# Smaller packets for the bulk loads and earlier transposes of gathered rows in a DLRM tower on eight cores

## The edit

Each of the five loads of W is cut into pieces of at most 512 columns (2 KB a partition, 256 KB in all), which all count on the semaphore of their part. Each broadcast of ids, 4 KB a partition, is issued as two halves of 2 KB. The transpose of a gathered group moves from between the two multiplies of duo FIRST - 1 to ahead of both multiplies of duo FIRST - 2. The gathers themselves stay as they were, one in flight.

```diff
+PIECE = 512
...
         def load_wide(queue, g):
-            queue.dma_start(wide[:, g % WIDE_RING, :], pick_ids[g:g + 1, :].to_broadcast([128, SLOTS * PER_CORE])).then_inc(wide_in[g], 16)
+            for half in (slice(0, 2 * PER_CORE), slice(2 * PER_CORE, None)):
+                queue.dma_start(wide[:, g % WIDE_RING, half], pick_ids[g:g + 1, half].to_broadcast([128, 2 * PER_CORE]))\
+                     .then_inc(wide_in[g], 16)
...
             def load_w(i):
-                sp.dma_start(w_sb[:, W_CUTS[i]:W_CUTS[i + 1]], w_pairs[:, W_CUTS[i]:W_CUTS[i + 1]]).then_inc(w_in[i], 16)
+                for at in range(W_CUTS[i], W_CUTS[i + 1], PIECE):
+                    part = slice(at, min(at + PIECE, W_CUTS[i + 1]))
+                    sp.dma_start(w_sb[:, part], w_pairs[:, part]).then_inc(w_in[i], 16)
...
-                act.wait_ge(wide_in[g], 16)
+                act.wait_ge(wide_in[g], 32)
...
-                dve.wait_ge(wide_in[g], 16)
+                dve.wait_ge(wide_in[g], 32)
...
                     if at == d:
                         hots(*b)
+                for s in GATHER_S:
+                    if FIRST[s] == d + 2:
+                        cols(s)
                 multiply(d, 0)
-
-                for s in GATHER_S:
-                    if FIRST[s] == d + 1:
-                        cols(s)
                 multiply(d, 1)
...
                     if at == W_START[2 * d]:
-                        pe.wait_ge(w_in[i], 16)
+                        pe.wait_ge(w_in[i], 16 * len(range(at, W_CUTS[i + 1], PIECE)))
```

## What the kernel has to compute

```python
e = jnp.stack([tbl_0[ids[:, 0]], ..., tbl_39[ids[:, 39]]], axis=1)      # 2048 x 40 x 32
idx_i, idx_j = _pair_indices(40)                                        # 780 pairs
t = jnp.einsum('bpe,pef->bpf', e[:, idx_i, :], W)                       # W: 780 x 32 x 32
p = jnp.einsum('bpf,bpf->bp', t, e[:, idx_j, :])
h = p @ dense_w + dense_b                                               # 16 columns
z = (h - mu) * jax.lax.rsqrt(var + LN_EPS) * gamma + beta
h = jnp.concatenate([z, dense_ctx], axis=1)
h = jnp.maximum(h @ W_top1 + b_top1, 0.0)
h = jnp.maximum(h @ W_top2 + b_top2, 0.0)
y = h @ W_top3
```

## The kernel as it stood

| | before |
|---|---|
| median of 3 runs | 156.76 us (156.74 to 157.28) |
| profiled execution: time, span of the slowest core | 157.75 us, 155.7 us |
| busy: TensorE, VectorE, ScalarE, GpSimd | 108.5, 83.9, 52.8, 31.0 us |
| chain that ended last, share of the DMA | 73%, gathers into `x_rows` 71% |
| DMA packets | 5846, 13.83 MB |

### Its profile

How to read it: one execution, slowest core, us unless ns; L and a number is a source line. 1 busy time by engine, 2 the same in 40 slices (tenths; PEclk the granted TensorE clock), 3 DMA queues, 4 the chain that set the end, 5 groups by cost and what they waited for, 6 DMA issues and landing times.

```text
span 155.7 us, 3370 instructions; the slowest of 8 cores (150.5 to 155.7 us)
## 1 busy us (share of the span) xinstructions
PE 108.5 (70%) x1488; PEld 59.2 (38%) x1488; DVE 83.9 (54%) x95; ACT 52.8 (34%) x59; POOL 31.0 (20%) x36
## 2 busy tenths in 40 slices
PE   6449978958992004999405999989910059999973
PEld 5224623524440003455103456534600034546771
DVE  2069949997530003878304779969920036994211
ACT  3069796969108999970000020000000000001120
POOL 0203011020202043223242424242242400000000
PEclk9965999996999555899985799999996555999999
DMA  3899999999999500000000000000000000000000
GB/s 49 198 282 337 225 242 325 236 267 177 210 256 392 206 13 4 8 8 4 13 4 8 4 13 4 8 8 8 8 4 8 4 4 0 4 0 6 0 0 0
DMA packets 5846, 13.83 MB, mean 89 GB/s; under 512 B 1480, under 2 KB 2632, under 8 KB 5576
## 3 DMA queue, kind: packets, MB, share of 16 engines
q1 hardware_dynamic: 4368, 12.55, 29.8%
q0 software_dynamic: 1024, 0.53, 2.6%
q10 hardware_dynamic: 440, 0.55, 1.6%
HBM read 13.62 MB, written 0.00 MB: 87 GB/s over the span
## 4 chain that ended last, share of the span: by engine, by line
DMA 73%; PE 16%; issue 7%; DVE 2%; POOL 1%; ACT 0%; POOLq 0%; DVEq 0%
DMA x_rows<-in_table,index 71%; PE h_ps L469 5%; PE t_ps L420 5%; PE t_ps L543 2%; DMA early_sb<-in_early 2%; PE t_ps L506 1%; POOL x_rows L225 1%; DVE hid L393 0%; PE t_ps L521 0%; PE t_ps L424 0%; DVE ln_rstd L389 0%; DVE hid L395 0%; DVE x_cols L364 0%; PE t_ps L514 0%; PE picked_ps L532 0%
## 5 line engine op out<-in xcount | busy, mean ns | idle before, releaser
L351 DVE TENSOR_TENSOR u<-t_ps,x_cols 128x1024 f32<-128x1024 f32 x50 | 58.2, 1213 | 16.3 <-PE t_ps L420 11.1
L420 PE MATMUL t_ps<-x_cols,w_sb 32*128 32x256 f32 x360 | 35.2, 458 | 35.1 <-issue 21.3
L225 POOL DMA_INDIRECT x_rows<-in_table,index x32 | 30.8, 963 | 93.2 <-DMA x_rows<-in_table,index 89.5
L420 PEld LDWEIGHTS t_ps<-x_cols,w_sb 32*128 32x128 f32 x360 | 22.0, 211 | 48.2 <-issue 30.4
L409 PE MATMUL picked_ps<-hot,tables_sb 128*32 128x256 f32 x368 | 25.4, 419 | 7.2 <-DVE hot L332 4.2
L275 ACT ACTIVATE hot<-wide,early_sb 128x1024 f32<-128x1024 int32 x22 | 25.0, 1137 | 14.3 <-PE picked_ps L409 7.7
L469 PE MATMUL h_ps<-u,dw 128*16 128x256 f32 x400 | 29.8, 416 | 0.0
L332 DVE TENSOR_SCALAR hot<-wide,early_sb 128x1024 f32<-128x1024 int32 x32 | 21.6, 745 | 5.6 <-DMA wide<-in_pick_ids 5.6
L278 ACT ACTIVATE hot<-hot 128x1024 f32<-128x1024 f32 x22 | 23.3, 1058 | 0.7
L364 DVE STREAM_TRANSPOSE x_cols<-x_rows 128x256 f32<-128x256 f32 x4 | 1.8, 445 | 34.8 <-DMA x_rows<-in_table,index 34.8
L409 PEld LDWEIGHTS picked_ps<-hot,tables_sb 128*32 128x32 f32 x368 | 12.5, 121 | 19.7 <-issue 11.2
(11 more groups left out here) (35 smaller groups left out, 20.0 us busy)
## 6 DMA issues: line engine op xcount, KB each, us to landing
wide<-in_pick_ids SPq DMA_DIRECT2D x6, 512.0 KB, 12.7
tables_sb<-in_pick_tables SPq DMA_DIRECT2D x6, 320.0 KB, 17.0
dw<-in_dense_w SPq DMA_DIRECT2D x4, 304.0 KB
w_sb<-in_w_pairs SPq DMA_DIRECT2D x1, 1216.0 KB, 26.6
tables_sb<-in_pick_tables SPq DMA_DIRECT2D x4, 256.0 KB, 11.5
w_sb<-in_w_pairs SPq DMA_DIRECT2D x1, 960.0 KB, 21.6
w_sb<-in_w_pairs SPq DMA_DIRECT2D x1, 704.0 KB, 16.2
consts_sb<-in_consts SPq DMA_DIRECT2D x1, 562.0 KB, 26.9
```

The costliest lines, as they stand in the source:

```text
L225: pool.indirect_dma_start(x_rows[:, j, n, :], None, table, bass.IndirectOffsetOnAxis(ap=index[:, j, n:n + 1], axis=0),).then_inc(gathered[ ...
L351: nc.vector.tensor_tensor(u[:, n % U_RING], t_ps[:, bank:bank + 2], x.to_broadcast([128, 2, 2, PER_CORE]), ALU.mult).then_inc(u_ok, 1)
L420: return nc.tensor.matmul(t_ps[:, bank, k, :], w_sb[rows, at:at + ROW], x_cols[rows, a, :], start=True, stop=True)
```

## Timing with the edit

The edit cost 2.5% of the run time.

| | before | after |
|---|---|---|
| median | 156.75 us (156.10 to 157.28, 4 runs) | 161.14 us (159.61 to 161.61, 4 runs) |
| ratio to before, 95% interval | | 1.0252 (1.0162 to 1.0342) |
| profiled execution: time, span of the slowest core | 157.75 us, 155.7 us | 160.92 us, 159.1 us |
| DMA packets | 5846, 13.83 MB | 8150, 13.83 MB |

The kernel became 4.4 us slower by the medians, 2.8%; the ratio estimated with its interval is 1.0252. Some executions are slow for reasons that aren't the kernel's, mostly with one die at a lower clock; the ratios leave them out, the medians keep them. The slowest core is core 0 now and was core 5 before; a comparison of single cores mixes the change with differences between cores, so what follows uses means over the eight cores where it can.

What follows compares the result with a forecast made beforehand. A series of 32 gathers, each started when the one before has landed, and the work behind the last set the end; 156.76 - 1 (under load) + 2 (behind the last gather) = 157.8 us, range 152.5 to 160.3 us.

Steps and rivals of the forecast that it cites:

- a little slower: Whole kernel: 157.8 us predicted from 156.76 us; slower by over 0.5% was given a chance of 0.48.
- 2 us added: Behind the last gather: 14 multiplies follow the transpose instead of 11, 3.4 us more work, partly taken up by VectorE's idle time.
- 0 to 3 us saved, likeliest 1: Five or six gathers running beside the bulk loads: saving counted from smaller competing packets, 1 us likeliest.
- the same bytes have to land: Bulk-load phase: cutting the loads leaves the bytes to be moved unchanged; no size of its own.
- The other side: Gathers under load take 5.5 instead of about 8.2 us, 8 us less; kernel about 150.8 us; faster by over 0.5%: 0.30.
- The three earlier transposes costing nothing: Transposes before the last one: they stall VectorE where it had idle time ahead of the next gather, cost 0.

## Looking back

### Why the prediction was right and where it was wrong

The main cause of the 4.4 us is the place of the last transpose: moved to ahead of duo 18, it holds three more multiplies, and TensorE's work that hangs on them, until the last gather has landed. With the last group's transpose moved alone, and nothing else of the change, the kernel took 158.91 us against 155.77 us, ratio 1.0232 (1.0149 to 1.0315), and the stretch from the last transpose to the end grew from 29.67 to 32.94 us (means of eight cores); in the changed kernel it is 33.27 us. TensorE is what this stretch waits for: it begins 1.61 us after the transpose in place of 0.50 us, since it has to wait for a first multiply, and then works 18.71 us in place of 16.21 us.

**Forecast: a little slower.** 157.8 us were predicted, within 152.5 to 160.3 us; 161.14 us were measured. The direction held, but the time lies above the range, and the step from 156.75 us was four times the forecast's 1 us. Two terms of the sum failed.

**"2 us added" behind the last gather was mis-sized; it measured 3.3 to 3.6 us.** The work was counted rightly, three multiplies, 3.4 us. Wrong was to take VectorE's idle time of 2.71 us as room for part of them: the waits stayed, 2.53 us before and 2.73 us after in the means of the cores. That idle time was TensorE's doing: with the clock granted at 0.50 after its long wait (1.2 of 2.4 GHz), 16 instructions of the sums took 1.84 us, at full clock 0.99 us. On a core of the execution before where the clock was at 1.00 for the products of duo 21, VectorE waited 0.32 us for them, in place of 1.32 us at 0.59. The moved products of duo 19 and sums of duo 17 joined the half-clock stretch and took 2.09 and 1.84 us, so VectorE had to wait again, 2.87 us on the slowest core. The Trainium skill, page "TensorE: Matmul & The Clock Gate", section "Part 1: The HAM clock gate", says that throttled is the default state and that activity releases it; by that rule the trace agrees, 0.50 behind the idle stretch and 1.00 later. How much of the tail's growth the clock made by itself wasn't tried. An estimate from rows: at full clock 16 products took 1.09 to 1.46 us and 16 sums 0.99 us, so the 12 and 16 moved instructions are worth about 2 of the 2.5 us that TensorE worked longer, and half clock the rest. With the last transpose moved by one multiply in place of three the tail grew by 1.03 us. So here each multiply pushed behind the gather cost about 1.1 us (3.3 / 3), through the work of TensorE that hangs on it, with next to no discount.

**"0 to 3 us saved, likeliest 1" under load: nothing was saved, and alone the new loads cost time.** With the new loads alone the kernel took 158.52 us against 155.77 us, ratio 1.0202 (1.0111 to 1.0293), and on the same chip the last gather ended 1.5 to 2.6 us later than with the old loads. The observation behind it, that a gather beside rows of 9.5 KB isn't slower than one beside 4 and 2 KB, held in so far as smaller packets didn't shorten the gathers as a whole. But it was a reason for no gain, and a saving was put down in spite of it; and "the same bytes have to land" doesn't say how fast. The Trainium skill, page "DMA: Bandwidth & Descriptors", section "Queues, rings and completion order", has each engine take turns between queues packet by packet; read so, smaller transfers would let a gather through sooner. The traces agree at most for the first gather (8.2 to 8.7 us with whole ids, 7.8 to 8.2 us with halves); the third to the fifth together got longer, 25.7 to 26.6 us in place of 24.7 to 25.2 us. W in pieces alone measured 1.0017 (0.9965 to 1.0069), ids in halves alone 1.0103 (0.9997 to 1.0209).

**The other side, nine gathers done by 54 us and 150.8 us in all, didn't come.** Six gathers had started by 50 us on every core, before and after.

**The three earlier transposes costing nothing held within what was resolved.** All four moved gave a tail of 33.14 us, the last alone 32.94 us; the mean spans of a core were 155.2 and 154.9 us. The times, 160.81 and 158.91 us, have ranges that overlap.

Open: the parts add up to more than the whole (2.3% for the last transpose, 2.0% for the loads, 2.5% together; the intervals allow it). In the changed kernel the mean span of a core grew by 3.9 us, the tail's 3.6 us of it, which leaves 0.3 us for the loads, and its eighth gather starts at 55.12 us, against 55.21 us before; with all four transposes moved and the old loads the kernel was already 5.0 us slower than the one before (160.81 against 155.77 us). What the loads cost inside the whole change is therefore open, and so is why the loads alone measured more. Why halved broadcasts lengthen the third to the fifth gather isn't known either.

### What to carry to other kernels

When an engine works its list in order, moving a wait earlier moves all that lies between behind the awaited event: count that work at its full price, and take idle time off only after asking which engine makes it. Idle time of one engine just behind a long wait can be another's at half clock, as the 2.71 us were here, and then it isn't room. Where transfers compete at full DMA engines, cutting the bulk ones smaller is to be tested by itself, as the gathers' sum over the whole load phase, since a shorter first one says little.

### What the runs showed that was not expected

- SyncE issued the last load of W as one in 1.11 us, and as five in 9.12 us. With W in pieces alone the five took 5.81 us and the load of the constants behind them 8.32 us (0.89 us on core 5 before), and that kernel measured no slower, 1.0017 (0.9965 to 1.0069). Here the longer issuing by itself cost nothing that could be measured.
- Two changes of loads that can't each be told from nothing (1.0017 and 1.0103) came to 1.0202 (1.0111 to 1.0293) together. The intervals allow a plain sum, 1.012, so nothing shows that the two act on each other.
- A hold at a PSUM bank is passed on whole: with one multiply more behind the gather, the 16 instructions of TensorE's next duo took 3.18 us in place of 2.09 us, and the tail grew by 1.03 us.
